# A two-sequence transformer block: attention tiles kept in PSUM, one sequence ahead of the other, and another order of loads and steps

## What was changed

- In sequence 0, k, v, u's product, the scan and the outputs stay in PSUM and are worked on in place; h1 of either sequence stays in PSUM (H1), is written by ScalarE in place and copied from there to its high part, and the convolution, which begins with the last tap, reads it there. The padded SBUF tile is gone. The output of the convolution's silu stays in PSUM too (CV).
- The four lists are new: sequence 0 goes ahead, and the steps of sequence 1's attention stand between sequence 0's later steps and its feed-forward part.
- x of sequence 0 is loaded in two halves, and its first two layernorms are done by halves, with their reciprocal roots on ScalarE instead of GpSimd. The first modulation weights are loaded ahead of x, and two of the four attention weight loads ahead of the other modulation weights.
- Three dummy matmuls on zeros stand between the first transposes and the gate products, and the squares of sequence 0's k and v move from GpSimd to ScalarE.

The core of the diff:

```diff
 TENSOR_PLAN = """
-    shift.0 shift.1 modulation.0 modulation.1 t1.0 q.0 t1.1 k.0 q.1 k.1 v.0 ig.0 ga.0 ssk.0 og.0 v.1 ssv.0 ig.1
-    ga.1 u.0 ssk.1 mem.0 og.1 oc.0 vo.0 ssv.1 wo.0 tw.0 u.1 mem.1 oc.1 t2.0 vo.1 up.0.0 wo.1 up.0.1 tw.1
-    down.0.0 up.0.2 down.0.1 up.0.3 down.0.2 up.0.4 down.0.3 t2.1 up.0.5 down.0.4 up.0.6 down.0.5 up.0.7
...
+    shift.0 shift.1 t1.0.0 warm.3 gate.0 t1.0.1 gate.1 chan q.0 k.0 v.0 ig.0 ssk.0 ssv.0 ga.0 t1.1.2 u.0 og.0 mem.0 q.1
+    oc.0 vo.0 k.1 wo.0 v.1 tw.0 ig.1 t2.0 ssk.1 ga.1 up.0.0 ssv.1 up.0.1 og.1 u.1 down.0.0 up.0.2 mem.1 up.0.3 down.0.1
+    oc.1 vo.1 up.0.4 down.0.2 wo.1 down.0.3 tw.1 up.0.5 up.0.6 up.0.7 t2.1 down.0.4 down.0.5 up.1.0 up.1.1 down.0.6
...
+        H1, CV = PS[2], PS[3]
+        k_home = [PA(0), W[1][2]]
+        v_home = [PB(0), W[1][3]]
...
             sp.dma_start(cT_sb[:, :], cT).then_inc(s("cT_in"), 16)
-            load_x(0, x_in[0])
             load_wmod(0)
+            load_x(0, x_in[0], 0)
+            load_x(0, x_in[1], 1)
             sp.dma_start(mats_sb[:, :, :], mats).then_inc(s("mats_in"), 16)
             sp.dma_start(par_sb[:, :], par).then_inc(s("par_in"), 16)
-            load_x(1, x_in[1])
+            load_wsm(0)
+            load_x(1, x_in[2])
+            load_wsm(1)
             load_wmod(1)
             load_wmod(2)
-            load_wsm(0)
-            load_wsm(1)
...
+            def full_then_high(b, hi, ps, scale, bias, full_ready, high_ready):
+
+                for c in range(KC):
+                    nc.scalar.activation(ps[:, c, :], ps[:, c, :], ACT.Identity, scale=scale(c),
+                                         bias=bias(c)).then_inc(s(full_ready), 1)
+                    act.wait_ge(s(full_ready), KC * b + c + 1)
+                    nc.scalar.activation(hi[:, c, :], ps[:, c, :], ACT.Copy).then_inc(s(high_ready), 1)
...
+            def rstd(b, i, p):
+                t = tiles(p)
+                act.wait_ge(s(f"var{i}"), parts(b, p))
+                rsqrt(rr[b][:, t[0]:t[-1] + 1], mv[b][:, t[0]:t[-1] + 1, 1], eps).then_inc(s(f"rstd{i}_{b}"), 1)
...
+            def sqk(b):
+
+                if b:
+                    act.wait_ge(s("wsm_ready"), 6)
+                for c in range(KC):
+                    act.wait_ge(s("k_psum"), KC * b + c + 1)
+                    nc.scalar.activation(W[b][5][:, c, :], k_home[b][:, c, :], ACT.Square).then_inc(s(f"sqk_ready{b}"), 1)
...
             def conv(b, c):
+
                 acc_ = W[b][0][:, c, :]
-                link(nc.vector.tensor_scalar(acc_, hpad[b][:, c, 0:T], col("cw0", c), col("cb", c),
-                                             ALU.mult, ALU.add))
-                for k in range(1, KCONV):
-                    ins = nc.vector.scalar_tensor_tensor(acc_, hpad[b][:, c, k:k + T], col(f"cw{k}", c), acc_,
+                dve.wait_ge(s("h1_hi"), KC * b + c + 1)
+                link(nc.vector.tensor_scalar(acc_, H1[:, c, :], col(f"cw{PAD}", c), col("cb", c), ALU.mult, ALU.add))
+                for k in range(PAD - 1, -1, -1):
+                    j = PAD - k
+                    ins = nc.vector.scalar_tensor_tensor(acc_[:, j:T], H1[:, c, 0:T - j], col(f"cw{k}", c), acc_[:, j:T],
                                                          ALU.mult, ALU.add)
...
             def mem(b):
                 dve.wait_ge(s("gamma_ready"), b + 1)
                 for c in range(KC):
                     dve.wait_ge(s("uc_psum"), KC * b + c + 1)
-                    nc.vector.tensor_tensor_scan(W[b][3][:, c, :], hpad[b][:, c, 0:T], PB(b)[:, c, :], 0.0,
+                    if b:
+                        dve.wait_ge(s("og_tanh"), KC * b + c + 1)
+                    nc.vector.tensor_tensor_scan(PB(b)[:, c, :], gm[b][:, c, :], PA(b)[:, c, :], 0.0,
                                                  ALU.mult, ALU.add).then_inc(s("mem_ready"), 1)
...
+            def warm(n):
+
+                pe.wait_ge(s("const_ready"), 1)
+                for i in range(n):
+                    mm(CV[:, 0, :], gtmp[:, 0, 0:P], gtmp[:, :, :].rearrange("p a c -> p (a c)"), start=True, stop=True)
```

More of the change, by code:

```diff
@@ L43 @@
 NR = NE * FE // P
+ALL = 2
 GATES = 3
@@ L115 @@
+    sqk.1 chunk.4 sqv.1 rstd.0.2 elow.0 chunk.5 rstd.1.2 elow.1 elow.2 rstd.0.3 elow.3 elow.4 elow.5 rstd.1.3 elow.6
+    elow.7
 """
@@ L162, in adaln_block_kernel @@
         hm = [sb(f"hm{b}", [P, NT, C]) for b in range(NB)]
-        hpad = [sb(f"hpad{b}", [P, KC, PAD + T]) for b in range(NB)]
+        gm = [sb(f"gm{b}", [P, KC, T]) for b in range(NB)]
         W = [[sb(f"w{b}_{i}", [P, KC, T]) for i in range(7)] for b in range(NB)]
@@ L199, in adaln_block_kernel, with tiles, parts @@
         f32 = lambda ap: ap.bitcast(FP32)
+        def tiles(p):
+            return range(NT) if p == ALL else range(2 * p, 2 * p + 2)
+        def parts(b, p):
+            return 2 * b + p + 1 if p < ALL else 2 * b + 1
         S = {}
@@ L221, in adaln_block_kernel @@
             S[name] = sem(name)
-        x_in = [sem(f"x_in{b}") for b in range(NB)]
+        x_in = [sem(f"x_in{i}") for i in range(NB + 1)]
         wmod_in = [sem(f"wmod_in{i}") for i in range(3)]
+        for name in "rstd0_ rstd1_ sqk_ready sqv_ready".split():
+            for b in range(NB):
+                S[f"{name}{b}"] = sem(f"{name}{b}")
         for name in "mg_psum mu_psum msilu mprod mgated mhi mlo mdown".split():
@@ new lines, in v @@
+            def v(b):
+                act.wait_ge(s("wsm_ready"), 2)
+                for m in range(KC):
+                    act.wait_ge(s("v_psum"), KC * b + m + 1)
+                    nc.scalar.activation(v_home[b][:, m, :], CV[:, m, :], ACT.Copy).then_inc(s("v_used"), 1)
+            def sqk(b):
[4 more added lines that the diff above has]
+                    nc.scalar.activation(W[b][5][:, c, :], k_home[b][:, c, :], ACT.Square).then_inc(s(f"sqk_ready{b}"), 1)
@@ L485, in xconv, with sqv @@
+            def sqv(b):
+                if b:
+                    act.wait_ge(s("wsm_ready"), 7)
+                for c in range(KC):
+                    act.wait_ge(s("v_psum"), KC * b + c + 1)
+                    nc.scalar.activation(W[b][6][:, c, :], v_home[b][:, c, :], ACT.Square).then_inc(s(f"sqv_ready{b}"), 1)
             def xconv(b):
                 table(SILU_SET)
+                if b:
+                    act.wait_ge(s("v_used"), KC)
+                else:
+                    act.wait_ge(s("mod_gate_sb"), NB)
+                    act.wait_ge(s("modc_ready"), 1)
@@ L487, in xconv @@
                 for c in range(KC):
                     act.wait_ge(s("conv_ready"), KC * b + c + 1)
[L489 to L499, removed]
+                    link(nc.scalar.activation(CV[:, c, :], W[b][0][:, c, :], ACT.Silu))
@@ L673, in link, with stats, normalise @@
                 dve.wait_ge(s("dve_order"), done(ins))
-            def stats(b, rows, ready):
-                for t in range(NT):
+            def stats(b, rows, ready, p=ALL):
+                for t in tiles(p):
                     at = done(nc.vector.bn_stats(st[b][:, t, :], rows[:, t, :]))
                 dve.wait_ge(s("dve_order"), at)
-                for t in range(NT):
+                for t in tiles(p):
                     last = nc.vector.bn_aggr(mv[b][:, t, :], st[b][:, t, :])
                 last.then_inc(s(ready), 1)
-            def normalise(b, dst, rows):
-                for t in range(NT):
+            def normalise(b, dst, rows, p=ALL):
+                for t in tiles(p):
                     last = nc.vector.tensor_scalar(dst[:, t, :], rows[:, t, :], mv[b][:, t, 0:1], rr[b][:, t:t + 1],
@@ L700, in minus_high, with var0, scaled0, shifted @@
                 nc.vector.tensor_tensor(lo[:, c, :], full, f32(hi[:, c, :]), ALU.subtract).then_inc(s(ready), 1)
-            def var0(b):
-                dve.wait_ge(x_in[b], 16)
-                stats(b, tok(W[b][0]), "var0")
+            def var0(b, p):
+                dve.wait_ge(x_in[parts(b, p) - 1], 16)
+                stats(b, tok(W[b][0]), "var0", p)
             at = {}
-            def scaled0(b):
+            def scaled0(b, p):
                 dve.wait_ge(s("mod_shift_sb"), b + 1)
-                dve.wait_ge(s("var0"), b + 1)
-                for t in range(NT):
-                    at["scaled", b] = done(nc.vector.scalar_tensor_tensor(
+                dve.wait_ge(s("var0"), parts(b, p))
+                for t in tiles(p):
+                    at["scaled", b, p] = done(nc.vector.scalar_tensor_tensor(
                         tok(W[b][1])[:, t, :], tok(W[b][0])[:, t, :], mv[b][:, t, 0:1], mod[:, b, 1, :],
                         ALU.subtract, ALU.mult))
-            def shifted(b):
-                dve.wait_ge(s("rstd0"), b + 1)
-                dve.wait_ge(s("dve_order"), at["scaled", b])
-                for t in range(NT):
-                    at["shifted", b] = done(nc.vector.scalar_tensor_tensor(
+            def shifted(b, p):
+                dve.wait_ge(s(f"rstd0_{b}"), 2 if p == 1 else 1)
```

(104 more changed lines are left out.)

197 lines of the change are left out of this document (98 added, 99 removed).

## What the kernel has to compute

```python
h = layernorm(x) * (1 + ca) + sa                         # modulation from c @ wmod
# the attention block (_long_block)
y = layernorm(h) * ln1w + ln1b                           # called h1 in the kernel
x_conv = silu(causal_conv1d(y, conv_w, kernel=4, per channel) + conv_b)
q, k = l2norm(y @ Wq), l2norm(y @ Wk)                    # per head of 16
v = layernorm(y @ Wv) * vnw + vnb                        # per head
u = sigmoid(x_conv @ Wig + big) * k * v
mem[t] = sigmoid(x_conv @ Wg + bg) * mem[t-1] + u[t]     # scan over the tokens
out = layernorm(mem) * q                                 # per head
out = (layernorm(out) * gnw + gnb) * sigmoid(x_conv @ Wog + bog)
h = h + out @ Wo
h = h + (silu(h2 @ Wgate) * (h2 @ Wval)) @ Wout          # h2 = layernorm(h), 1024 hidden
x = x + ga * h
z = layernorm(x) * (1 + cb) + sb
x = x + gb * (top 4 of 16 experts of width 176, gated, plus a shared one of 352)(z)
```

## Where the time went without the edit

| | us |
|---|---|
| time, median of three | 424.5 |
| the profiled execution's own time | 423.73 |
| its span in the trace | 421.9 |
| TensorE busy over the span | 382.1 |
| VectorE busy | 271.4 |
| ScalarE busy | 199.0 |
| GpSimd busy | 114.6 |
| TensorE idle, 0 to 120 us | 30.4 |
| TensorE idle, 120 to 400 us | 2.8 |
| TensorE idle, 400 us to the end | 6.6 |

### One profiled run, no edit

How to read it: one execution, slowest core, us unless ns; L and a number is a source line. 1 busy time by engine, 2 the same in 40 slices (tenths; PEclk the granted TensorE clock), 3 DMA queues, 4 the chain that set the end, 5 groups by cost and what they waited for, 6 DMA issues and landing times.

```text
span 421.9 us, 4540 instructions
## 1 busy us (share of the span) xinstructions
PE 382.1 (91%) x1588; PEld 290.4 (69%) x1588; DVE 271.4 (64%) x429; ACT 199.0 (47%) x310; POOL 114.6 (27%) x96
## 2 busy tenths in 40 slices
PE   3769796977699999999989999999999999999993
PEld 1548563524268878887777888888888888888872
DVE  3897996758666446575888555555556555655763
ACT  1526628996583253374465333433343334344331
POOL 1344595002423000113433311221122112224310
PEclk9959898999699999999999999999999999999998
DMA  8700021001320000002543263224432543124321
GB/s 277 268 0 2 0 63 38 0 2 34 114 99 28 1 2 0 0 15 90 153 142 115 60 198 124 87 87 145 118 88 92 146 113 89 42 93 132 120 76 50
DMA packets 18646, 34.80 MB, mean 82 GB/s; under 512 B 2464, under 2 KB 5920, under 8 KB 18624
## 3 DMA queue, kind: packets, MB, share of 16 engines
q1 hardware_dynamic: 18624, 34.52, 26.1%
HBM read 33.39 MB, written 1.11 MB: 82 GB/s over the span
## 4 chain that ended last, share of the span: by engine, by line
PE 66%; DVE 19%; ACT 9%; issue 3%; DMA 1%; SPq 0%; DVEq 0%; ACTq 0%
PE ps L1219 10%; PE ps L1220 10%; PE ps L1221 10%; PE ps L1247 5%; PE ps L1244 5%; PE ps L1243 5%; DVE w L763 4%; PE ps L1170 3%; PE ps L1175 3%; PE ps L1171 3%; PE ps L1003 2%; PE ps L1020 2%; PE ps L1004 2%; ACT w L433 2%; ACT w L434 2%
## 5 line engine op out<-in xcount | busy, mean ns | idle before, releaser
L345 POOL TENSOR_TENSOR wsm_lo<-w,wsm_hi 128x768 fp32r<-128x768 f32 (+1 forms) x40 | 71.4, 1785 | 182.5 <-ACT wsm_hi L618 170.3
L1219 PE MATMUL ps<-b_hi,wsm_hi 128*128 128x512 f32 x200 | 79.5, 398 | 0.0
L1220 PE MATMUL ps<-b_hi,wsm_lo 128*128 128x512 f32 x200 | 79.1, 395 | 0.0
L1221 PE MATMUL ps<-b_lo,wsm_hi 128*128 128x512 f32 x200 | 79.1, 395 | 0.0
L630 ACT ACTIVATE a_hi<-w 128x512 fp32r<-128x512 f32 x50 | 31.6, 632 | 92.3 <-DVE w L957 92.2
L953 DVE TENSOR_TENSOR w<-w,gate_b 128x512 f32<-128x512 f32 x44 | 47.4, 1077 | 39.5 <-ACT w L624 39.4
L962 DVE TENSOR_TENSOR a_lo<-w,a_hi 128x512 fp32r<-128x512 f32 x50 | 34.6, 692 | 32.8 <-ACT a_hi L630 32.8
L624 ACT ACTIVATE w<-ps 128x512 f32<-128x512 f32 x50 | 29.7, 595 | 31.5 <-PE ps L1221 31.5
L1219 PEld LDWEIGHTS ps<-b_hi,wsm_hi 128*128 128x128 f32 x200 | 37.6, 188 | 9.5 <-DVE w L957 0.5
L1221 PEld LDWEIGHTS ps<-b_lo,wsm_hi 128*128 128x128 f32 x200 | 37.6, 188 | 9.1
L1220 PEld LDWEIGHTS ps<-b_hi,wsm_lo 128*128 128x128 f32 x200 | 37.6, 188 | 8.8
(11 more groups left out here) (147 smaller groups left out, 625.1 us busy)
## 6 DMA issues: line engine op xcount, KB each, us to landing
w<-in_wmoe SPq DMA_DIRECT2D x33, 384.0 KB, 3.2
gate_b<-w_rows SPq DMA_DIRECT2D x16, 256.0 KB, 4.3
w<-in_x SPq DMA_DIRECT2D x4, 512.0 KB, 4.5
stage<-in_wff SPq DMA_DIRECT2D x4, 512.0 KB, 6.8
gate_b<-w_rows SPq DMA_DIRECT2D x8, 224.0 KB, 3.5
w<-in_wmod SPq DMA_DIRECT2D x3, 512.0 KB, 6.3
w<-in_wsm SPq DMA_DIRECT2D x3, 512.0 KB, 8.3
gate_b<-w_rows SPq DMA_DIRECT2D x8, 192.0 KB, 3.5
```

The source lines that it names most:

```text
L345: return nc.gpsimd.tensor_tensor(lo, raw, f32(hi), ALU.subtract)
L1219: mm(bank, mgu(wsm_hi, slot, k, which), b_hi[b][:, k, :], start=k == 0, stop=False)
L1220: mm(bank, mgu(wsm_lo, slot, k, which), b_hi[b][:, k, :], start=False, stop=False)
L1221: last = mm(bank, mgu(wsm_hi, slot, k, which), b_lo[b][:, k, :], start=False, stop=k == KC - 1)
```

## A guess before measuring

TensorE was taken to bound the kernel from the first feed-forward products on; about 11 us of its early idle time and about 5 us of clock made 16 us, so 424.5 - 16 = 408.5 us, range 398 to 419.

## On the chip

New time over old: 0.9438, so faster.

The changed kernel takes 401.33 us (median of four runs, 400.61 to 401.69), the kernel before, timed beside it, 424.6 us: a ratio of 0.9438, 95% interval 0.9421 to 0.9454, so about 23 us less. The profiled execution spans 399.2 us, where the one of before spans 421.9.

The account below looks back on a forecast made before the run.

Parts of the forecast that it names:

- TensorE bounds the kernel from the first feed-forward products on: From 120 us TensorE was busy 19.59 of 20 us at full clock; only the first 120 us could win.
- VectorE is held up by GpSimd in the convolution: Convolution steps, 1512 ns on SBUF operands beside GpSimd, would take 0.75 us with h1 in PSUM; twelve save 9.1 us.
- some 13 us of VectorE go: In the convolution and line 831: 9.1 us from twelve steps, some 2 each from four opening multiplications and line 831.
- Sequence 0's first up-product near 90 us instead of 121: Start of sequence 0's feed-forward part: estimated near 90 us, since sequence 0 no longer waits for the second convolution.
- About 11 of the 30.4 us idle go: TensorE's first 120 us: about 11 us of idle time go, since loading and the first layernorm stay.
- about 5 us of clock come back: TensorE's first 120 us, slowed to 0.91 and 0.83 in two windows: about 5 us of clock won back.
- Fewer pauses and the dummy products win back the clock: TensorE's first 120 us: fewer pauses and the dummy products were to win back about 5 us of clock.
- Feed-forward products wait in the queue behind sequence 1's chain and eat the gain: TensorE's queue: four more waits of up to 4.9 us and a lower clock would give 427 us; slower had chance 0.08.

Follow-up runs that it names:

- second form of the order alone: Kernel before with sequence 0 ahead, tiles in SBUF, both first layernorms early, sequence 0's convolution ahead of sequence 1's, more sequence 1 products in sequence 0's waits: 438.04 us.

## Looking back

### Why the prediction was right, and where it was too small

**The main cause.** The changed kernel is 23 us faster (401.33 us against 424.6) because 19.6 us of sequence 0's feed-forward products, five up and four down, now run on TensorE in the waits of sequence 1's attention, where the kernel before had 5.6 us of them, and because that attention still ends earlier, at 120.4 us instead of 127.9. With those products and their steps on ScalarE and VectorE put behind the attention again, and nothing else altered, the kernel took 418.7 us: TensorE then idled 12.0 us between 80 and 120 us instead of 0.6. The order alone does not do it. Put into the kernel before, with its tiles in SBUF, it made 443.1 and 438.0 us in the two forms tried, because the attention then ended 33 and 29 us later than in the kernel before. The place of h1, the normalised input of the attention that the convolution reads, is the smaller cause beside it: with h1 in SBUF, in the otherwise changed kernel, the time was 408.65 us, the attention's last step started at 128.6 us, about as in the kernel before, and the gain that was left was nearly the 14.0 us of products brought forward. Taken back one at a time the two are worth 17.4 and 7.3 us, more than the gain together; they were not taken back both at once.

**TensorE bounds the kernel from the first feed-forward products on, so the gain lies in the first 120 us.** Right. In all eight kernels timed (before, after, and six variants of them) the span is the start of the last attention step, less the feed-forward work ahead of it, plus 298.4 to 299.6 us.

**VectorE is held up by GpSimd in the convolution; with h1 in PSUM a step takes 0.75 us, and some 13 us of VectorE go.** Right in mechanism and size. The steps took 1512 ns and take 748. The convolution in full, with its opening multiplications, went from 23.8 us of VectorE (18.1 + 5.7) to 12.2. The kernel before shows the cause by itself. Where GpSimd was idle, from 44.5 to 49.2 us, three steps took 2.33 us, and beside its work 4.56, 4.55 and 7.00 (VectorE, then GpSimd; the bracket is the idle time ahead):

```profile
44.84 2.33 DVE L763 SCALAR_TENSOR_TENSOR w<-hpad,par_sb,w 128x512 f32<-128x512 f32 x3
...
56.27 7.00 DVE L763 SCALAR_TENSOR_TENSOR w<-hpad,par_sb,w 128x512 f32<-128x512 f32 x3
```

```profile
49.15 2.22 POOL L379 TENSOR_TENSOR w<-w 128x512 f32<-128x512 f32 x2 [4.62 <-ACT w L499]
...
55.91 5.37 POOL L345 TENSOR_TENSOR wff_lo<-stage,wff_hi 128x1024 fp32r<-128x1024 f32 x2
```

In the run with h1 in SBUF, three steps took 6.17 us beside GpSimd's splitting of weights, 2.31 in the changed kernel beside the same work. The Trainium skill's page SBUF — State Buffer, section Who interferes with whom, says that a VectorE instruction with two inputs in SBUF contends with a GpSimd instruction that reads SBUF, and that one with at most one input in SBUF, outside the two-port modes, doesn't contend. The same page of the Trainium skill, section Summary: rules for kernel authors, says that in the first case the second one to issue is fully blocked until the first finishes. The trace agrees: a step with both inputs in SBUF took about 2.06 us (6.17 / 3) where GpSimd was at work, and 0.75 us with one of them in PSUM.

**Sequence 0's first up-product near 90 us instead of 121.** The 121 was a misreading: it came at 118.2 us in the kernel before. In the changed kernel it came at 83.8, so 34 us earlier; with h1 in SBUF it came at 92.0. The reason given, that sequence 0 no longer waits for the second convolution, holds: in the kernel before, the chain that ended last runs through sequence 1's convolution on VectorE, up to 61.9 us, before sequence 0 gets on to its output gate.

**About 11 of the 30.4 us idle go, and about 5 us of clock come back: 16 us.** This is the step that was too small. In the first 120 us, 14.9 us of idle time went (30.4 to 15.5), over the span 15.3, and TensorE's busy time fell by 7.4 us, from 382.1 to 374.7, though it includes 4.4 us of dummies: 22.7 us of span together. The terms were guessed as shares of a stage's idle time. The sum that held needs no share. From the lists before and after one counts which feed-forward products stand ahead of the last attention step (14.0 us more), and adds how much earlier that step comes (7.6 us). The first of these could have been counted beforehand, the second only estimated.

**Fewer pauses and the dummy products win back the clock.** Half wrong. Fewer pauses do go with a higher clock. The prediction named the windows at 0.91 and 0.83; the lowest in the kernel before was 0.74, from 20 to 40 us, behind a wait of 4.9 us. In the changed kernel the clock is 1.00 from 20 to 60 us and, in the profile's windows up to 300 us, from 80 us on; from 60 to 80 us, where a wait of 2.4 us stands, it is 0.91. Where the products were put behind the attention again it fell to 0.91 and 0.83 between 80 and 120 us. The dummies have no part in the gain: without them the kernel took 400.0 us. Behind a wait for the first normalised rows (3.6 us with them, 2.7 without) the clock was at half speed (0.50) from 16 to 19 us with them and from 15 to 17 us without, and it came back to 1.00 either way. With them the slow stretch falls on the dummies and the gate products behind take 1.89 us instead of 3.07, but they cost 4.4 us of TensorE, and the first attention product starts 1.6 us later.

**Feed-forward products wait in the queue behind sequence 1's chain and eat the gain, with waits of up to 4.9 us.** This did not happen in the changed kernel. (The 4.9 us were called the longest wait of the kernel before; its longest is the 7.0 us for the first weights, and 4.9 the longest behind it.) The 19.6 us of products cost the chain 2.8 us (its last step at 120.4 us against 117.5 without them), and TensorE's largest wait from 76 to 130 us is 0.6 us. In the two kernels with the order alone, in the layout before, it did happen: TensorE stood 8.2 us at sequence 1's gated product of k and v, with feed-forward products behind it in the queue, while ScalarE did reciprocal roots and a silu in turn.

**Small parts.** The loads' order is worth 1.6 us, hardly more than the noise: with the old one the kernel took 402.9 us, as TensorE's first product waited 7.4 us for its weights instead of 5.7.

**What stays open.** Which other part of the new layout lets the order pay. Beside h1, the change shares two groups of banks between the sequences, takes v's mean square right behind k's (in the kernel before it waited 4.6 us for the output gate's tanh), and keeps k, v and the scan of sequence 0 in PSUM. It also does sequence 0's first layernorms by halves, with their reciprocal roots and the squares of its k and v on ScalarE; the two kernels with the order alone lack these steps too, and none of them was tried by itself. The convolution's tile accounts for 7.3 us, and in the second of the two kernels sequence 0's convolution ran at full pace (2.33 us for three steps); the kernel before with the new order is 37 to 42 us slower than the changed one. How the rest is divided was not tried. Nor does it follow that no order of the old layout would gain, since two were tried.

### What to carry to other kernels

Where one engine is full from some point on, work out the end as a sum: when the last step of the part ahead of that point starts, less the full engine's work that is already done by then. An order that brings such work forward pays only if the chain it is put into does not get longer by more than that, so look what holds the chain up (here, for 7.3 us of it: two operands in SBUF while GpSimd reads there) and measure the chain's end, not the first start of the work brought forward. Dummy products are worth nothing where the clock comes back as soon without them: ask which products would stand in the slow stretch otherwise, and whether the dummies delay them.

### What the runs showed of the hardware that was not expected

- The cost of an SBUF operand beside GpSimd is not a fixed factor. In the run with h1 in SBUF, three steps took 6.17 us for sequence 0's first half and 4.08 for its second; in the kernel before, a step took 1.51 us in the mean, and in the second form of the order alone, where GpSimd had no work meanwhile, three steps took 2.33 us.
- The opening multiplication of the convolution has only one tile as its input, and still it took, with h1 in SBUF, 2.49 us beside GpSimd and 0.54 just as GpSimd began, and 0.80 from PSUM in the changed kernel. In the second form of the order alone it took 0.54 us twice with GpSimd idle. So in these runs PSUM was the slower place for it when GpSimd was idle, and the faster one beside GpSimd.
- The contention moves with the order. The shifting of sequence 1's rows, with all its tiles in SBUF, took 1.67 us for its four instructions before (at 18.55 us) and takes 5.14 after, as it now falls beside GpSimd's work:

```profile
33.44 5.14 DVE L773 SCALAR_TENSOR_TENSOR hm<-w,rr,mod 128x256 f32<-128x256 f32 x4
```
